# A graph-network kernel: new orders for the window marks, the rests, the table reads and the tail, and one of four gathered pairs normalised on ScalarE

### What does this kernel compute?

```
h = relu(layernorm(x))                      # x: 50000 x 128
rel_in  = concat(h[src], h[dst], edge_attr) # 25000 edges, sorted by dst, 3 x 128
rel_eff = relu(rel_in @ re_w1 + re_b1) @ re_w2 + re_b2      # 384 -> 256 -> 128
agg     = segment_sum(rel_eff, dst, 50000)
out     = x + relu(concat(h, agg) @ ea_w1 + ea_b1) @ ea_w2 + ea_b2  # 256 -> 256 -> 128
```

### What was edited?

ScalarE normalises the last of the four pairs of gathered blocks from group 4 on (`FIRST` is 3), VectorE the other three, and a semaphore of its own counts ScalarE's. VectorE marks both windows right behind the normalisation. The low part of the second tile's sums goes from the end of a joint step into the next one, ahead of `invert`; the result of the first tile goes ahead of the rests, and the low part of the second tile's features ahead of `edge_lows`. SyncE reads the table of the second window ahead too. GpSimd waits for the low part of the effects in place of the low sums. ScalarE takes the second tile's features ahead of the middle parts. In the pair steps ScalarE and VectorE take their pieces in another order.

```diff
--- before.py
+++ after.py
@@ -165,6 +165,7 @@
         inverse = sem("inverse")
         shift_set = sem("shift_set")
         normed = [sem(f"normed{r}") for r in range(3)]
+        act_normed = sem("act_normed")
         edges_turned = sem("edges_turned")
         edge_hi_set = sem("edge_hi_set")
         edge_lo_set = sem("edge_lo_set")
@@ -195,6 +196,16 @@
         rel_low_set = sem("rel_low_set")
 
         pool_passed = sem("pool_passed")
+
+        def dve_blocks(e):
+            return T - 0 if e <= FIRST else T - 1
+
+        def normed_wait(eng, e, k):
+            mine = dve_blocks(e)
+            if k < mine:
+                eng.wait_ge(normed[0], sum(dve_blocks(n) for n in range(e)) + k + 1)
+            else:
+                eng.wait_ge(act_normed, sum(T - dve_blocks(n) for n in range(e)) + k - mine + 1)
 
         def rows(t, start):
             return t[start:start + G, :].rearrange("(p k) f -> p k f", k=T)
@@ -383,8 +394,9 @@
                 for r in (1, 2):
                     if j + 3 < NJ:
                         load_x(r, j + 3)
-                if j + 2 < NJ:
-                    ahead[1, j + 2] = begins_of(1, j + 2)
+                for r in (1, 2):
+                    if j + 2 < NJ:
+                        ahead[r, j + 2] = begins_of(r, j + 2)
                 store_rel(e, True)
                 store(1, j, True)
 
@@ -403,6 +415,9 @@
                 for r in (1, 2):
                     if j + 3 < NJ:
                         load_x(r, j + 3)
+                for r in (1, 2):
+                    if fast and j + 2 < NJ:
+                        ahead[r, j + 2] = begins_of(r, j + 2)
                 store(1, j, fast)
                 if j == NJ - 1:
                     store(2, j, fast)
@@ -417,7 +432,7 @@
                 b = e % 2
                 for k in ks:
                     if e >= 2:
-                        pool.wait_ge(normed[0], T * (e - 2) + k + 1)
+                        normed_wait(pool, e - 2, k)
                     for s, idx in ((0, src_all), (1, dst_all)):
                         nc.gpsimd.indirect_dma_start(
                             gath[b][:, s, k, :], None, x,
@@ -473,7 +488,7 @@
                 pass
 
             def joint_step(e, j):
-                pool.wait_ge(agg_lo_set, tile_no(2, j) + 1)
+                pool.wait_ge(rel_low_set, e)
                 if e + 1 < EG:
                     low_ea(e + 1)
                 set_dst(e)
@@ -495,7 +510,7 @@
                 wait(pe, edge_hi_set, 2 * e)
                 wait(pe, edge_lo_set, e)
                 for k in range(T):
-                    pe.wait_ge(normed[0], T * e + k + 1)
+                    normed_wait(pe, e, k)
                     for s in range(2):
                         last = nc.tensor.transpose(edge_ps[s][:, k * P:(k + 1) * P], h[0][:, s * T + k, :], ident[:, :])
                 last.then_inc(edges_turned, 1)
@@ -720,6 +735,16 @@
                 if T - 1 in ks:
                     last.then_inc(normed[r], T)
 
+            def normalise_edges(e):
+                act.wait_ge(shift_set, e + 1)
+                wait(act, edges_turned, e)
+                for k in range(dve_blocks(e), T):
+                    for s in range(2):
+                        t = 2 * k + s
+                        last = nc.scalar.activation(h[0][:, s * T + k, :], gath[e % 2][:, s, k, :], ACT.Identity,
+                                                    bias=shift[e % 2][:, t:t + 1], scale=rs[e % 2][:, t:t + 1])
+                    last.then_inc(act_normed, 1)
+
             def before_edge(e, fast):
                 return edge_turn(e - 1, fast) if e > 0 else -1
 
@@ -730,6 +755,7 @@
             nc.scalar.activation(root[:, :], eps[:, :], ACT.Sqrt)
             high_ea(0, True)
             deviations(0, 0, None)
+            normalise_edges(0)
             high_edges(0)
             act.wait_ge(loaded[0], LOADS[0])
 
@@ -743,6 +769,8 @@
                     high_features(1, 0)
                 if e + 1 < EG:
                     deviations(e + 1, e + 1, pair_of(e + 1) if e + 1 <= FIRST else None)
+                if e + 1 < EG:
+                    normalise_edges(e + 1)
                 if last and fast:
                     high_sums(1, 0, fast)
                 edge_highs(e, fast)
@@ -790,30 +820,36 @@
                 if e + 1 < EG:
                     high_edges(e + 1)
                 edge_highs(e, True)
+                if more:
+                    high_features(2, j + 1)
                 edge_mids(e)
                 if more:
-                    high_nodes(2, j + 1, True)
+                    high_sums(2, j + 1, True)
 
             def pair_step(j, fast):
                 turn = node_turn(1, j, fast)
                 more = j + 1 < NJ
                 if more:
                     normalise(1, j + 1, fast)
+                hidden_turned(1, j, turn, 0)
                 if j + 2 < NJ:
                     deviations(stats_turn(j + 2, fast), None, j + 2)
-                hidden_turned(1, j, turn, 0)
+                high_hidden(1, j, turn, 0, before_node(1, j, fast))
                 hidden_turned(1, j, turn, 1)
-                for c in range(C):
-                    high_hidden(1, j, turn, c, before_node(1, j, fast))
-                if more:
-                    normalise(2, j + 1, fast)
+                high_hidden(1, j, turn, 1, before_node(1, j, fast))
+                if more:
+                    normalise(2, j + 1, fast, range(0, 1))
                 hidden_turned(2, j, turn + 1, 0)
+                high_hidden(2, j, turn + 1, 0, before_node(2, j, fast))
+                if more:
+                    normalise(2, j + 1, fast, range(1, 2))
                 hidden_turned(2, j, turn + 1, 1)
-                for c in range(C):
-                    high_hidden(2, j, turn + 1, c, before_node(2, j, fast))
-                if more:
-                    for r in (1, 2):
-                        high_nodes(r, j + 1, fast)
+                if more:
+                    high_nodes(1, j + 1, fast)
+                high_hidden(2, j, turn + 1, 1, before_node(2, j, fast))
+                if more:
+                    normalise(2, j + 1, fast, range(2, T))
+                    high_nodes(2, j + 1, fast)
 
             run(act, edge_step, enter, joint_step, pair_step)
 
@@ -868,7 +904,7 @@
 
             def normalise_edges(e, ks):
                 wait(dve, edges_turned, e)
-                for k in ks:
+                for k in ks[:dve_blocks(e) - ks.start]:
                     for s in range(2):
                         t = 2 * k + s
                         last = nc.vector.tensor_scalar(h[0][:, s * T + k, :], gath[e % 2][:, s, k, :], rs[e % 2][:, t:t + 1],
@@ -1047,8 +1083,6 @@
                 if e + 1 < EG:
                     low_edges(e + 1)
                 edge_lows(e)
-                if last and fast:
-                    low_sums(2, 0)
 
             def low_nodes(r, j):
                 low_features(r, j)
@@ -1069,41 +1103,52 @@
                 spreads(*what)
                 if j > 0:
                     node_results(2, j - 1, True)
+                low_sums(2, j)
                 invert(*what)
                 if e + 1 < EG:
                     normalise_edges(e + 1, range(T))
-                if more:
-                    mark(1, j + 1)
+                mark(1, j + 1)
+                mark(2, j + 1)
                 low_hidden(1, j)
                 low_hidden(2, j, range(0, 1))
-                if more:
-                    low_nodes(1, j + 1)
+                low_nodes(1, j + 1)
                 low_hidden(2, j, range(1, C))
                 if e + 1 < EG:
                     low_edges(e + 1)
                 edge_results(e, True)
-                if more:
-                    mark(2, j + 1)
+                node_results(1, j, True)
                 edge_rests(e)
-                node_results(1, j, True)
+                low_features(2, j + 1)
                 edge_lows(e)
-                if more:
-                    low_nodes(2, j + 1)
+                if e == EG - 1:
+                    low_sums(2, j + 1)
 
             def pair_step(j, fast):
                 more = j + 1 < NJ
                 if j + 2 < NJ:
-                    prepare(stats_turn(j + 2, fast), None, j + 2)
+                    what = (stats_turn(j + 2, fast), None, j + 2)
+                    statistics(*what)
+                    totals(*what)
+                    squares(*what)
+                    spreads(*what)
                 if j > 0:
                     node_results(2, j - 1, fast)
+                if j + 2 < NJ:
+                    invert(*what)
                 low_hidden(1, j)
-                if more:
-                    (mark if fast else mark_all)(1, j + 1)
+                if more and fast:
+                    mark(1, j + 1)
+                    mark(2, j + 1)
+                low_hidden(2, j, range(0, 1))
+                if more:
+                    if not fast:
```

(8 more changed lines are left out.)

### What does the profiler show before the change?

One profiled execution on the slowest core, in us unless ns is written; L12 is line 12 of the kernel. 1 busy time (PEld: TensorE's weight loads), 2 busy tenths in 40 slices (PEclk: granted clock), 3 DMA queues, 4 the chain that ended last, 5 costly groups with the idle time before them and its releaser, 6 DMA issues.

```text
span 942.2 us, 19484 instructions
## 1 busy us (share of the span) xinstructions
PE 891.5 (95%) x5446; PEld 745.3 (79%) x5446; DVE 846.0 (90%) x2353; ACT 688.5 (73%) x1376; POOL 472.2 (50%) x502
## 2 busy tenths in 40 slices
PE   4879999999999999999999999999999999999986
PEld 3658888888888888888888888888888888888764
DVE  5978999999999999999999999999999999999744
ACT  1457787777877777778777787787887887777663
POOL 7745455545645545555554554654564555452000
PEclk8989999999999999999999999999999999999987
DMA  7245666665766675675666566666666567566451
GB/s 221 79 125 167 202 208 189 216 202 181 212 197 190 191 223 194 190 219 188 191 209 208 179 212 199 194 197 209 201 196 213 189 190 219 192 184 207 152 148 48
DMA packets 128212, 177.40 MB, mean 188 GB/s; under 512 B 19680, under 2 KB 71648, under 8 KB 128096
## 3 DMA queue, kind: packets, MB, share of 16 engines
q1 hardware_dynamic: 115552, 150.36, 49.5%
q0 software_dynamic: 12544, 25.72, 10.3%
HBM read 130.54 MB, written 45.46 MB: 187 GB/s over the span
## 4 chain that ended last, share of the span: by engine, by line
PE 52%; DVE 23%; ACT 11%; issue 9%; DMA 3%; SPq 1%; POOL 1%; DVEq 0%; ACTq 0%; POOLq 0%
PE l_ps L552 27%; PE l_ps L557 14%; PE agg_ps L517 4%; ACT hid_hi L710 4%; DVE lo L887 4%; DVE rel L898 3%; DVE hid_lo L905 3%; ACT hid L704 3%; DVE hot L930 3%; DVE lo L881 3%; DVE lo L892 3%; PE l_ps L575 3%; ACT hi L677 2%; PE l_ps L579 2%; PE l_ps L576 2%
## 5 line engine op out<-in xcount | busy, mean ns | idle before, releaser
L422 POOL DMA_INDIRECT gath<-in_x,src_all x196 | 209.3, 1068 | 52.5 <-issue 37.9
L422 POOL DMA_INDIRECT gath<-in_x,dst_all x196 | 195.4, 997 | 60.5 <-issue 60.5
L438 POOL TENSOR_TENSOR ea_lo<-ea_in,ea_hi 128x512 fp32r<-128x512 f32 x45 | 58.3, 1296 | 273.7 <-DVE lo L892 273.7
L718 ACT ACTIVATE h<-xin,shift,rs 128x128 f32<-128x128 f32 x392 | 165.5, 486 | 0.0
L704 ACT ACTIVATE hid<-l_ps,b1n 128x512 f32<-128x512 f32 x196 | 133.5, 682 | 42.5 <-PE l_ps L557 42.5
L552 PE MATMUL l_ps<-hi,w1n_hi 128*128 128x512 f32 x392 | 155.8, 398 | 1.3 <-ACT hid L704 1.3
L905 DVE TENSOR_TENSOR hid_lo<-hid,hid_hi 128x512 fp32r<-128x512 f32 x196 | 130.2, 687 | 28.5 <-ACT hid_hi L710 28.5
L552 PE MATMUL l_ps<-hi,w1n_lo 128*128 128x512 f32 x392 | 155.2, 396 | 0.0
L557 PE MATMUL l_ps<-lo,w1n_hi 128*128 128x512 f32 x392 | 123.1, 395 | 0.0
L710 ACT ACTIVATE hid_hi<-hid 128x512 fp32r<-128x512 f32 x196 | 117.6, 627 | 0.0
L874 DVE TENSOR_SCALAR h<-gath,rs,shift 128x128 f32<-128x128 f32 x392 | 105.4, 361 | 2.0 <-DVE shift L865 0.3
(11 more groups left out here) (105 smaller groups left out, 1847.3 us busy)
## 6 DMA issues: line engine op xcount, KB each, us to landing
win<-rel_rows SPq DMA_DIRECT2D x392, 98.0 KB
xin<-in_x_tiles SPq DMA_DIRECT2D x98, 256.0 KB, 5.8
xt<-in_x_turned SPq DMA_DIRECT2D x98, 256.0 KB, 5.4
out<-res SPq DMA_DIRECT2D x98, 256.0 KB, 2.7
rel_rows<-rel_row SPq DMA_DIRECT2D x49, 392.0 KB, 2.4
ea_in<-in_ea_t SPq DMA_DIRECT2D x49, 256.0 KB, 3.4
gath<-in_x,src_all POOLq DMA_INDIRECT x196, 5.5
gath<-in_x,dst_all POOLq DMA_INDIRECT x196, 5.5
```

What stands on the lines that cost most here:

```text
L422: nc.gpsimd.indirect_dma_start(gath[b][:, s, k, :], None, x, bass.IndirectOffsetOnAxis(ap=idx[:, e * T + k:e * T + k + 1], axis=0)).then_i ...
L718: last = nc.scalar.activation(h[r][:, k, :], xin[r][j % 3][:, k, :], ACT.Identity, bias=shift[j % 2][:, b:b + 1], scale=rs[j % 2][:, b:b + 1])
```

### What were the times without the change?

| | before |
|---|---|
| median time | 942.14 us |
| the profiled execution | 944.39 us, span 942.2 us |
| PE busy | 891.5 us (95%) |
| VectorE (DVE) busy | 846.0 us (90%) |
| ScalarE (ACT) busy | 688.5 us (73%) |
| GpSimd (POOL) busy | 472.2 us (50%) |
| of the 200 us from 400 to 600: PE, DVE, ACT, POOL busy | 196.92, 188.37, 156.30, 108.58 us |

### What happened to the run time?

Slower: a run takes 3.4% more time than it did.

The change makes the kernel slower: 975.06 us (968.63 to 977.4, 4 runs) against 941.97 us (941.62 to 942.71), a ratio of 1.0339, 95% interval 1.0286 to 1.0392.

A forecast was written before the change was run, and what follows sets the result against it. TensorE was taken to set the pace in the joint steps; 942.1 us less 17 us (0.37 us a joint step) and 1 us (pair steps) gives 924 us, 918 to 932 in 8 of 10 cases.

The forecast's parts named there:

- TensorE sets the pace: Joint steps: TensorE is nearly without a break, and one step repeats after 17.97 us.
- one wait of a step: TensorE's wait ahead of the second window sum, 0.28 us a step, 22.9 us over the run; should go.
- the 17 us forecast: Gain over 46 joint steps at 0.37 us a step, between 13 us as the least and 22.9 us the most.
- The second window should land before its early mark: Window loads: four table reads leave the stretch where eight loads took 6.28 us to issue, so the window lands in time.
- The way to the slower side: Late second window makes VectorE hold back layer-2 low halves; 0.5 us a step beyond slack gives about 948 us; slower 0.06.
- The later store of the effects eats slack only: Effect rows stored after one more 0.6 us eviction; eats part of the window loads' slack, stays off TensorE's path.
- The table reads taken out of the loads help: Four reads of the second window's table leave the 6.28 us issue stretch of eight window loads; no separate gain given.
- VectorE is relieved by a pair of blocks: Two of eight normalising operations go to ScalarE; VectorE loses about 0.53 us a step, paying for waits at the early mark.
- The last steps give 1 us: Three pair steps at the end: 1 us gained, as hidden halves are handed on earlier.

### Why was the prediction wrong?

The main cause: the second mark, moved to the front of VectorE's list, closes a loop that is longer than TensorE's work of a step. Behind the mark stand VectorE's low parts and edge results; from these come the effects that are stored; the windows for the next mark are loaded only once the store has landed; and VectorE, which works in order, stands idle until they have. Once around took 19.23 us in the step read from the trace and 18.95 us in the mean, against 17.97 us of a step before and 17.53 us of TensorE's own work. Moving this one mark early in the kernel before, with nothing else changed, raised the time from 942 to 1050.9 us (one run). Moving it back behind the edge results in the changed kernel, with everything else kept, gave 932.4 us in place of 975.1.

**TensorE sets the pace, and one wait of a step can be taken from it.** Right of the kernel before, but not of the changed one, where the loop sets the pace. With the second mark moved back to the middle of the step in the changed kernel, TensorE was busy for all of the 600 us looked at, the step took 17.53 us in place of 17.97, and the joint steps took 19.5 us less, near the 17 us forecast. In the changed kernel this wait went too (22.9 us to 5.7 us), but 51.6 us of waiting for the edge results came in its place.

**"The second window should land before its early mark."** This is the step that failed. The prediction drew it from the four table reads that leave the window loads. It counted the issues of the window loads and not their way from issue to landing, nor where the first issue starts. The first of the eight issues follows the landing of the effects' store, about 2.5 us behind the end of `edge_lows`; the eight take 4.06 us even without the table reads; the last load lands 3.33 us later in the mean. In the step read from the trace the first mark ended at 433.4 us, 7.9 us after the start of the statistics that follow `edge_lows` (425.6), and the second mark could start at 436.0 us only. VectorE's idle time ahead of the marks went from 3.0 to 109.3 us. The trace of the kernel before had a warning: there the issues of the eight loads ran from 446.36 us for 6.28 us, without the reads, 2.2 us in all, the last would have been issued at some 450.1 us, and an early mark would have been due at 452.0 us, when the normalising ended. That left an estimated 1.9 us for the landing, less than the 2.4 us from issue to landing that the page of the profile gives for the store.

**The way to the slower side was named, but sized too small and given a chance of 6%.** The prediction said that a late second window would hold back VectorE, and put it at 948 us, with 0.5 us a step beyond VectorE's slack. The joint steps lost 0.97 us each, 44.8 us, counted from before, and 1.34 us each counted from the 17.6 us step that was forecast. What was missed is that the wait feeds itself: the lower halves, the edge results and the next store all stand behind the mark, so lateness is not absorbed by slack but handed on to the next window. Putting the four table reads back among the window loads, 2.2 us more of issue, cost 76.9 us, 1.52 us in every joint step and the rest mostly in the tail.

**The later store of the effects eats slack only.** Right by itself. With the second mark alone put back, the new order of the store cost nothing: from the first to the last `edge_lows` it was 854.3 us, against 854.8 before. This held as long as no mark depended early on the window.

**The table reads taken out of the loads help.** The eight issues went from 6.3 to 4.1 us. That shortens the loop, though not by enough; with the reads left in, the changed kernel took 1051.9 us. With the second mark late they buy nothing that these runs show.

**VectorE is relieved by a pair of blocks.** It was, by 24.6 us of busy time in all (846.0 to 821.4), but the relief went into the wait for the window. With all four pairs on VectorE the kernel took 979.3 us, not distinct from 975.1.

**The last steps give 1 us.** Mis-sized: the stretch behind the last joint step went from 51.2 to 40.2 us. With the pair steps of ScalarE and VectorE alone put back to the old order, in the kernel with the mark in the middle, that stretch was 49.5 in place of 39.8 us, and the kernel 8.7 us slower. The prediction named only hidden halves that are handed on earlier. The granted TensorE clock, which it did not count, has a part in it: from the last `edge_lows` to the end it was 0.83 in the kernel before and 0.98 in the changed one. With the old orders put back it was 0.86 in place of 1.00, and TensorE was busy 35.9 in place of 31.0 us with as many matmuls, which is half of those 9.7 us; the other half is idle time.

### What carries over to other kernels?

Before a wait is moved ahead in an engine's list, follow what stands behind it around to what it waits for. If that comes back, add up the loop with landings of DMAs and issues of the queue, and compare it with the step of the engine that sets the pace; slack of the engine that waits does not help inside a loop. Place the consumer of a loaded block as late as its own consumer allows: here, six VectorE pieces later turned a loss of 3.4% into a gain of 3.2%, about a third of which is the new orders of the pair steps. Right behind the normalisation the mark closed the loop; behind the edge results, its old place, TensorE waited for it (17.9 us).

### What did the runs show that had not been expected?

- The window loads land late: the load that the mark waits for landed 3.33 us behind its issue in the mean of 43 steps, beside 2.4 us for the store of effects, which is four times as large as one such load. With the table reads back between the first four loads and the last four it was 2.65 us. So a longer issue does not lengthen the loop by its full size: 2.2 us more of it cost 1.52 us a step.
- Two kernels whose pace is set by the loop vary more from run to run: the changed one from 968.63 to 977.4 us, and with all four pairs on VectorE from 973.3 to 982.98 us, against 912.71 to 913.14 us where TensorE sets the pace. In two neighbouring steps of the changed kernel the last window load landed 3.21 and 3.95 us behind its issue, and the loop took 18.52 and 19.23 us from store to store (407.16, 425.68, 444.91). So variation of a landing goes into the step there; that the spread between runs comes from this was not shown.
- The orders of three pair steps, 5% of the time, were worth 8.7 us; an estimated half of it came by the granted clock, 1.00 in place of 0.86 in the tail.
- The wait recorded on TensorE understated what could be gained. Ahead of the second window sum it was 0.28 us a step, or 13 us for 46; with the mark in the middle the joint steps took 19.5 us less, 0.42 us each. The four transposes ahead of the sum count 0.60 us busy in the timeline, but where nothing waits the chain gives them 0.44 us.
